# State-space loop: one product and one scan of 1024 columns in place of two of each over 512

## The chip, the cores and the metric

The kernel runs on all 8 cores of one Trainium2 chip. Each core computes two of the 16 sequences (256 tokens of 128 features each) through the whole program, without talking to the others. The metric is device time in microseconds (us) of the slowest core, the median of several runs. A core has TensorE (PE; its weight loads are called PEld), VectorE (DVE), ScalarE (ACT), GpSimd (POOL) and SyncE (SP), each with a queue of its own that it works off in order. They wait for each other on semaphores. TensorE writes into PSUM, which has 8 banks of 512 float32 columns in each of 128 partitions.

## The reference, cut to what matters

The program is eight stages, each followed by a layer norm over x plus the stage's output: four pairs of an attention-like and a feed-forward part. The change touches only the fifth, a selective state-space layer (Mamba) with 256 channels and 16 states per channel:

```python
def step(h, inp):                      # over the 256 tokens t
    d_t, B_t, C_t, x_t = inp
    dA = jnp.exp(d_t[..., None] * A)   # decay, per channel and state
    h = dA * h + (d_t * x_t)[..., None] * B_t[:, None, :]
    y = jnp.einsum('bdn,bn->bd', h, C_t)
    return (h, y)
_, ys = jax.lax.scan(step, h0, xs)
y = jnp.swapaxes(ys, 0, 1) + D * xt
y = y * silu(z)                        # then the output projection
```

## The kernel before, in words

The stages run one after the other; each is a block in which every engine has its own program, written out in order by hand. There is no scheduler: the order in the code is the order in each queue. Stage `m2` (`selective_scan`) is the one that is touched. Its channels lie on partitions in two halves of 128 (`NCH` = 2, index k), and the 2 x 256 tokens of a core's sequences side by side on 512 columns. The recurrence is solved state by state (`NST` = 16, index n) by a scan instruction along the columns. The decays at column 0 and column 256 are zero, so that each sequence starts afresh.

For each pair q = (n, k), 32 in all:

- PE spreads row n of B over the 128 partitions (`broadcast`, L1876), and likewise row n of C (L1879), once per n. B has banks 0 and 1 in turn, C banks 2 and 3.
- ACT writes the decays exp(delta * A) into a PSUM bank (L1844; bank 4 for k = 0, bank 7 for k = 1), and copies C from PSUM to SBUF, once per n (`cs`, L1850).
- DVE multiplies `dx` (delta times x) with B from PSUM into `dbu` (L1964), and then scans decays and `dbu` into the states `h` (L1974). The product of q + 1 stands ahead of the scan of q in its queue.
- POOL multiplies `h` with `cs` into `hc` (L1805). The very last one, q = 31, is done by DVE (L1978).
- PE adds `hc` into the output's bank 5 or 6 by a matmul with the identity (L1896; each shows as two records).

The rings are `RA` = 2 decay banks, `RD` = 3 buffers of `dbu`, `RH` = 4 of `h`, `RC` = 3 of `hc`, and 2 of `cs`. PE's queue holds, for each n, the broadcast of n + 2 and then the two sums of n. After the loop come `y` times silu(z) (DVE, L1984), the output projection and the layer norm. The semaphores that matter are `b_ps` and `c_ps` (B or C is in PSUM), `c_kept` (C is in SBUF), `dbu_done`, `dA_done`, `h_done`, `hc_done` and `sum_done`.

Of the kernel before, what the change touches and what calls it, by code (L numbers as in the profile page):

```python
# [186 lines left out]
class Program:  # L187
# [4 lines left out]
    def build(self):  # L192
        nc = self.nc
        with ExitStack() as c:
# [9 lines left out]
            self.act_pad = c.enter_context(nc.sbuf_tensor("act_pad", [P, 1], F32))  # L204
            self.ps = [c.enter_context(nc.psum_tensor(f"bank{i}", [P, 512], F32)) for i in range(8)]
            self.out_done = [nc.alloc_semaphore(name=f"out_done{s}") for s in range(S)]
# [1518 lines left out]
    def selective_scan(self, sb):  # L1725
# [4 lines left out]
        NB = NTOK  # L1730
        NQ = NST * NCH
# [35 lines left out]
        def main():  # L1767
            sz, xt, delta, dx, cv = (sb(n, [P, NCH, NB]) for n in ("sz", "xt", "delta", "dx", "cv"))
            bc, bc_hi, dbl = sb("bc", [64, NB], F32R), sb("bc_hi", [64, NB], F32R), sb("dbl", [P, NB])
            ab, en, rl, one, lw = (sb(n, [P, NCH, NB]) for n in ("abs", "en", "relu", "one", "log"))  # L1770
            dbu, h, hc, cs = (sb(n, [P, k, NB]) for n, k in (("dbu", RD), ("h", RH), ("hc", RC), ("cs", 2)))
# [18 lines left out]
            first_tap = sem("first_tap")  # L1790
            diag_done, last_read = sem("diagonal_ready"), sem("last_readout")
            y_done, chain, a_exp, a_neg = sem("gated_ready"), sem("dve_chain"), sem("a_exp"), sem("a_negated")
# [4 lines left out]
            def gpsimd(pool, ahead):  # L1797
                ahead(pool)
                for q in range(NQ - 1):
                    n = q // NCH  # L1800
                    pool.wait_ge(h_done, q + 1)
                    pool.wait_ge(c_kept, n + 1)
                    if q >= RC:
                        pool.wait_ge(sum_done, q - RC + 1)
                    pool.tensor_tensor(hc[:, q % RC, :], h[:, q % RH, :], cs[:, n % 2, :], ALU.mult).then_inc(hc_done, 1)  # L1805
                for s in range(S):
                    tail[s].pool(pool)

            def scalar(act, ahead):
# [27 lines left out]
                act.wait_ge(a_neg, 1)  # L1837
                for q in range(NQ):
                    n, k = divmod(q, NCH)
                    if q < NCH:  # L1840
                        act.wait_ge(dx_done, k + 1)
                    if q >= RA:
                        act.wait_ge(h_done, q - RA + 1)
                    act.activation(after_first(dA[q % RA]), after_first(delta[:, k, :]), ACT.Exp,  # L1844
                                   scale=am[:, k, n:n + 1]).then_inc(dA_done, 1)
                    if k == 0:
                        act.wait_ge(c_ps, n + 1)
                        if n >= 2:
                            act.wait_ge(hc_done, 2 * n - 2)
                        act.activation(cs[:, n % 2, :], ps[bC[n % 2]][:], ACT.Copy).then_inc(c_kept, 1)  # L1850
                for s in range(S):
                    tail[s].act(act)

            def tensor(pe, ahead):
# [4 lines left out]
                for k in range(NCH):  # L1859
                    self.keep_running(ps[bC[1]], 12)  # L1860
# [3 lines left out]
                self.keep_running(ps[bC[1]], 6)  # L1864
                pe.wait_ge(dt_kept, 1)
# [5 lines left out]
                def broadcast(n):  # L1871
                    if n >= 2:
                        pe.wait_ge(dbu_done, 2 * n - 2)
                    elif n == 1:
                        pe.wait_ge(bc_kept, 1)
                    nc.tensor.matmul(ps[bB[n % 2]][:], sel[:, n * P:(n + 1) * P], bc[:], start=True, stop=True).then_inc(b_ps, 1)  # L1876
                    if n >= 2:
                        pe.wait_ge(c_kept, n - 1)
                    nc.tensor.matmul(ps[bC[n % 2]][:], sel[:, (NST + n) * P:(NST + n + 1) * P], bc[:], start=True,  # L1879
                                     stop=True).then_inc(c_ps, 1)  # L1880

                broadcast(0)
                broadcast(1)
# [4 lines left out]
                for q in range(NQ):  # L1888
                    n, k = divmod(q, NCH)
                    if k == 0 and n + 2 < NST:  # L1890
                        broadcast(n + 2)
                    if q < NQ - 1:
                        pe.wait_ge(hc_done, q + 1)
                    else:
                        pe.wait_ge(last_read, 1)
                    nc.tensor.matmul(ps[bY[k]][:], self.idF[:], hc[:, q % RC, :], start=False,  # L1896
                                     stop=(n == NST - 1)).then_inc(sum_done, 1)
                for s in range(S):
                    tail[s].pe_residual()
                for k in range(NCH):  # L1900
                    for s in range(S):
# [5 lines left out]
                        if k == NCH - 1:  # L1907
                            m.then_inc(tail[s].y_ps, 1)
                self.keep_running(ps[bB[0]], 12)
                for s in range(S):  # L1910
                    tail[s].pe(pe)
                self.keep_running(ps[bB[0]], 8)

            def vector(dve, ahead):
# [30 lines left out]
                for k in range(NCH):  # L1945
                    dve.wait_ge(rl_done, k + 1)
                    dve.wait_ge(sp_step, k + 1)
                    v.memset(dA[k][:, 0:NB:T], 0.0)
                    v.tensor_tensor(rl[:, k, :], rl[:, k, :], one[:, k, :], ALU.add).then_inc(sp_step, 1)
                for k in range(NCH):  # L1950
# [6 lines left out]
                def inputs(q):  # L1957
                    n, k = divmod(q, NCH)
                    if q < NCH:
                        dve.wait_ge(dx_done, k + 1)  # L1960
                    dve.wait_ge(b_ps, n + 1)
                    if q >= RD:
                        dve.wait_ge(h_done, q - RD + 1)
                    v.tensor_tensor(dbu[:, q % RD, :], dx[:, k, :], ps[bB[n % 2]][:], ALU.mult).then_inc(dbu_done, 1)  # L1964

                inputs(0)
                for q in range(NQ):
                    if q + 1 < NQ:
                        inputs(q + 1)
                    dve.wait_ge(dbu_done, q + 1)  # L1970
                    dve.wait_ge(dA_done, q + 1)
                    if q >= RH:
                        dve.wait_ge(hc_done, q - RH + 1)
                    v.tensor_tensor_scan(h[:, q % RH, :], dA[q % RA], dbu[:, q % RD, :], 0.0, ALU.mult, ALU.add).then_inc(h_done, 1)  # L1974
                dve.wait_ge(c_kept, NST)
                dve.wait_ge(sum_done, NQ - RC)
                dve.wait_ge(h_done, NQ)
                v.tensor_tensor(hc[:, (NQ - 1) % RC, :], h[:, (NQ - 1) % RH, :], cs[:, (NST - 1) % 2, :],  # L1978
                                ALU.mult).then_inc(last_read, 1)
                for k in range(NCH):  # L1980
                    dve.wait_ge(sum_done, NQ - NCH + k + 1)
# [479 lines left out]
```

## Time and profile before

| what | value |
|---|---|
| median of 3 runs | 483.71 us (483.16 to 502.96) |
| span of the profiled execution, slowest core (core 1) | 480.7 us, 3.0 us under the median; the page gives no other time of that execution |
| spans of the 8 cores | 475.9 to 480.7 us |
| busy over the span | PE 434.6, DVE 384.9, ACT 234.1, POOL 201.9 us |
| first scan to the end of the last on core 1 | 297.80 to 351.97 us |
| DVE's waits in 297 to 352 us | 0.4 us in all, once, for PE's B |
| first gate product after the loop | 353.41 us |

A row of the timeline gives start and duration in us, the engine, the line of the kernel, what it writes and reads, and in brackets how long its engine had been idle before and who ended that. The duration of an instruction runs to the end of its pipeline, so that a successor which waits for nothing starts a little before that end; what an instruction costs its engine is the distance between starts. A matmul's end is modelled. The granted clock of TensorE is given as a share of 2.4 GHz: 1.00 is 2.4 GHz, 0.50 is 1.2 GHz. The critical chain that the page shows covers only the last few per cent of the span, not the loop, so the loop is read from the timeline and the waits.

### The profile page before, as it was taken

How to read it: one execution, taken by the hardware profiler on the slowest of the kernel's cores; microseconds unless marked ns; L12 is line 12 of the kernel's file. 1: busy time of each engine (PE TensorE's matmuls, PEld its weight loads, DVE VectorE, ACT ScalarE, POOL GpSimd, SP SyncE). 2: the span in 40 equal slices, each digit the busy share in tenths (PEclk: the TensorE clock that was granted, in tenths of full speed). 3: DMA queues.
4: the chain of work that ended last, by engine and by line, in shares of the span. 5: the costliest groups of instructions: out<-in, count | busy, mean ns of one | idle time of the engine just before them, and what ended most of it. 6: DMA issues, size and time to landing. Idle time of an engine off the chain costs nothing. (4 is left out here: it accounts for less than half of the span.)

```text
span 480.7 us, 6909 instructions; the slowest of 8 cores (475.9 to 480.7 us)
## 1 busy us (share of the span) xinstructions
PE 434.6 (90%) x2358; PEld 319.9 (67%) x2358; DVE 384.9 (80%) x761; ACT 234.1 (49%) x411; POOL 201.9 (42%) x188
## 2 busy tenths in 40 slices
PE   8989899879999998999999975988878999988894
PEld 6877556768898998877777742322246777766663
DVE  5987587759888855498888689999977988858895
ACT  3350964144444435277766286555515777523120
POOL 2883244245445422423664341777731455332101
PEclk9998999989999999989999995699999999999899
DMA  6830300320000000026230060000002230000000
GB/s 144 261 111 2 88 0 1 109 79 1 0 1 1 3 1 23 9 95 164 87 98 1 0 155 0 1 0 0 1 0 94 83 117 0 0 2 0 2 1 22
DMA packets 10875, 21.15 MB, mean 44 GB/s; under 512 B 3060, under 2 KB 5720, under 8 KB 10776
## 3 DMA queue, kind: packets, MB, share of 16 engines
q1 hardware_dynamic: 10376, 18.72, 13.0%
q0 software_dynamic: 320, 1.84, 1.7%
q8 instruction: 19, 0.31, 0.2%
q14 instruction: 16, 0.13, 0.1%
q10 hardware_dynamic: 144, 0.15, 0.1%
HBM read 20.44 MB, written 0.26 MB: 43 GB/s over the span
## 5 line engine op out<-in xcount | busy, mean ns | idle before, releaser
L1178 DVE TENSOR_TENSOR f_hl<-bank,f_hh 128x512 fp32r<-128x512 f32 x92 | 63.1, 689 | 3.9 <-ACT f_hh L918 1.5
L861 POOL TENSOR_TENSOR f_w_l<-f_w_in,f_w_h 128x1024 fp32r<-128x1024 f32 (+1 forms) x19 | 41.0, 2160 | 48.1 <-ACT f_w_h L884 48.1
L1169 DVE CAST f_hh<-bank 128x512 fp32r<-128x512 f32 x66 | 45.5, 689 | 10.1 <-ACT bank L907 8.7
L284 PE MATMUL bank<-still 128*128 128x256 bf16 x394 | 51.4, 284 | 1.4 <-POOL still L324 1.1
L1805 POOL TENSOR_TENSOR m_hc<-m_h,m_cs 128x512 f32<-128x512 f32 x31 | 39.4, 1270 | 24.3 <-DVE m_h L1974 24.3
L871 POOL TENSOR_TENSOR f_acc<-f_acc,f_tmp 128x512 f32<-128x512 f32 x20 | 25.8, 1290 | 50.4 <-DVE f_tmp L1140 50.4
L284 PEld LDWEIGHTS bank<-still 128*128 128x128 bf16 x394 | 39.4, 102 | 10.3 <-issue 3.1
L1896 PE MATMUL bank<-m_hc,idF 128*128 128x512 f32 x64 | 38.3, 697 | 8.6 <-POOL m_hc L1805 8.6
L1380 POOL TENSOR_TENSOR a_up_in<-a_up_in 128x256 f32<-128x256 f32 x32 | 23.9, 760 | 49.3 <-DVE a_up_in L1643 49.2
L62 PE MATMUL bank<-f_hh,f_w_h 128*128 128x512 f32 x92 | 40.7, 442 | 3.3 <-DVE f_hl L1178 3.3
L907 ACT ACTIVATE bank<-bank 128x512 f32<-128x512 f32 x52 | 30.1, 584 | 22.5 <-PE bank L963 22.5
L1974 DVE TENSOR_TENSOR_SCAN m_h<-bank,m_dbu 128x512 f32<-128x512 f32 x32 | 38.7, 1212 | 0.0
L64 PE MATMUL bank<-f_hl,f_w_h 128*128 128x512 f32 x92 | 36.4, 395 | 0.0
L63 PE MATMUL bank<-f_hh,f_w_l 128*128 128x512 f32 x92 | 36.2, 393 | 0.0
L1844 ACT ACTIVATE bank<-m_delta,m_a 128x510 f32<-128x510 f32 x32 | 22.1, 690 | 26.2 <-DVE m_h L1974 24.0
L907 ACT ACTIVATE bank<-bank,f_b 128x512 f32<-128x512 f32 x40 | 26.4, 661 | 15.6 <-PE bank L963 15.1
L1402 ACT ACTIVATE a_pt<-bank 128x512 f32<-128x512 f32 x32 | 18.7, 594 | 25.7 <-PE bank L1524 25.7
L1539 PE MATMUL bank<-a_va,a_pt 128*128 128x65 f32 x256 | 31.0, 275 | 0.0
L1539 PEld LDWEIGHTS bank<-a_va,a_pt 128*128 128x128 f32 x256 | 29.8, 192 | 0.9
L1896 PEld LDWEIGHTS bank<-m_hc,idF 128*128 128x128 f32 x64 | 10.8, 204 | 28.7 <-POOL m_hc L1805 25.1
L1654 DVE TENSOR_REDUCE a_negm<-bank 128x2 f32<-128x512 f32 x32 | 22.0, 689 | 6.4 <-PE bank L1498 5.9
L62 PEld LDWEIGHTS bank<-f_hh,f_w_h 128*128 128x128 f32 x92 | 17.4, 189 | 13.4 <-DVE f_hl L1178 5.5
(377 smaller groups left out, 1107.2 us busy)
## 6 DMA issues: line engine op xcount, KB each, us to landing
f_w_in<-in_f_w SPq DMA_DIRECT2D x19, 512.0 KB, 5.2
a_up_in<-in_a_up SPq DMA_DIRECT2D x5, 512.0 KB, 7.3
f_w_in<-in_f_w SPq DMA_DIRECT2D x8, 256.0 KB, 5.2
m_sel<-in_m_sel POOLq DMA_DIRECT2D x1, 1024.0 KB, 10.5
f_sel<-in_f_sel POOLq DMA_DIRECT2D x3, 256.0 KB, 8.5
a_fw_in<-in_f_w SPq DMA_DIRECT2D x1, 576.0 KB, 4.1
a_cs<-in_a_cs SPq DMA_DIRECT2D x2, 256.0 KB, 6.7
a_wout<-in_a_wout SPq DMA_DIRECT2D x1, 512.0 KB, 9.0
```

The costliest lines, as they stand in the source:

```text
L62: nc.tensor.matmul(out, wh, xh, start=start, stop=False)
L63: nc.tensor.matmul(out, wl, xh, start=False, stop=False)
L64: return nc.tensor.matmul(out, wh, xl, start=False, stop=stop)
L284: self.nc.tensor.matmul(bank[:, 0:T], self.still[:, 0:P], self.still[:], start=True, stop=True)
L861: pool.tensor_tensor(w_l[:, e % WR, :], w_in[:, e % RAW, :], w_h[:, e % WR, :].bitcast(F32), ALU.subtract).then_inc(w_low, 1)
L907: act.activation(hidden, hidden, act_fn, bias=b1[:, k:k + 1] if biases else 0.0).then_inc(h_act, 1)
L1169: v.tensor_copy(hh[:, k % HR, :], hidden).then_inc(h_high, 1)
L1178: v.tensor_tensor(hl[:, k % HR, :], hidden, hh[:, k % HR, :].bitcast(F32), ALU.subtract).then_inc(h_split, 1)
L1539: m = nc.tensor.matmul(out, pt[:, n % NP, k * T + t * P:k * T + (t + 1) * P], va[:, k, h, :], start=(k == 0), stop=(k == KC - 1))
L1805: pool.tensor_tensor(hc[:, q % RC, :], h[:, q % RH, :], cs[:, n % 2, :], ALU.mult).then_inc(hc_done, 1)
L1896: nc.tensor.matmul(ps[bY[k]][:], self.idF[:], hc[:, q % RC, :], start=False, stop=(n == NST - 1)).then_inc(sum_done, 1)
L1974: v.tensor_tensor_scan(h[:, q % RH, :], dA[q % RA], dbu[:, q % RD, :], 0.0, ALU.mult, ALU.add).then_inc(h_done, 1)
```

## The change

The 8 banks become one PSUM tensor, so that an access may run over two neighbours. The decays of both halves of a state lie in two neighbouring banks (0 and 1, or 2 and 3 in turn). One product (`dx` of both halves times the same B, read twice) and one scan of 1024 columns serve both halves, except that the last state is scanned in two halves. B and C have one bank each (4 and 7), so that a broadcast waits until the B (or C) before it has been read. PE issues broadcast n + 3 ahead of the sums of n, and at the start only broadcast 0 ahead of DVE's first product. The rings hold both halves: `dbu` 2, `h` 3, `hc` 2 states; `cs` 3. ACT does the two decays of a state and then the copy of C. The zero boundary columns are set by one memset in place of two.

```diff
-        RA, RD, RH, RC = 2, 3, 4, 3
+        RA, RD, RH, RC, RS = 2, 2, 3, 2, 3
...
-            bX, bZ, bDBL, bDP, bB, bC, bY = (4, 7), (5, 6), 0, (4, 7), (0, 1), (2, 3), (5, 6)
+            bX, bZ, bDBL, bDP, bB, bC, bY = (4, 7), (5, 6), 2, (0, 1), 4, 7, (5, 6)
-            dA = [ps[bank][:] for bank in bDP]
+            dA = [self.banks[:, r * NCH * NB:(r + 1) * NCH * NB] for r in range(RA)]
...
+                for n in range(NST):
+                    pool.wait_ge(h_done, n + 1)
+                    pool.wait_ge(c_kept, n + 1)
+                    for k in range(NCH if n < NST - 1 else 1):
+                        if n >= RC:
+                            pool.wait_ge(sum_done, NCH * (n - RC) + k + 1)
+                        pool.tensor_tensor(hc[:, n % RC, k, :], h[:, n % RH, k, :], cs[:, n % RS, :],
+                                           ALU.mult).then_inc(hc_done, 1)
...
+                for n in range(NST):
+                    if n >= RA:
+                        act.wait_ge(h_done, n - RA + 1)
+                    for k in range(NCH):
+                        if n == 0:
+                            act.wait_ge(dx_done, k + 1)
+                        act.activation(after_first(dA[n % RA][:, k * NB:(k + 1) * NB]), after_first(delta[:, k, :]), ACT.Exp,
+                                       scale=am[:, k, n:n + 1]).then_inc(dA_done, 1)
+                    act.wait_ge(c_ps, n + 1)
+                    if n >= RS:
+                        act.wait_ge(hc_done, NCH * (n - RS + 1))
+                    act.activation(cs[:, n % RS, :], ps[bC][:], ACT.Copy).then_inc(c_kept, 1)
...
                 def broadcast(n):
-                    if n >= 2:
-                        pe.wait_ge(dbu_done, 2 * n - 2)
+                    if n:
+                        pe.wait_ge(dbu_done, n)
+                    nc.tensor.matmul(ps[bB][:], sel[:, n * P:(n + 1) * P], bc[:], start=True, stop=True).then_inc(b_ps, 1)
+                    if n:
+                        pe.wait_ge(c_kept, n)
+                    nc.tensor.matmul(ps[bC][:], sel[:, (NST + n) * P:(NST + n + 1) * P], bc[:], start=True,
                                      stop=True).then_inc(c_ps, 1)
...
+                broadcast(1)
+                broadcast(2)
+                for n in range(NST):
+                    if n + 3 < NST:
+                        broadcast(n + 3)
+                    for k in range(NCH):
+                        if n < NST - 1 or k == 0:
+                            pe.wait_ge(hc_done, NCH * n + k + 1)
+                        else:
+                            pe.wait_ge(last_read, 1)
+                        nc.tensor.matmul(ps[bY[k]][:], self.idF[:], hc[:, n % RC, k, :], start=False,
+                                         stop=(n == NST - 1)).then_inc(sum_done, 1)
...
+                def inputs(n):
+                    if n == 0:
+                        dve.wait_ge(dx_done, NCH)
+                    dve.wait_ge(b_ps, n + 1)
+                    if n >= RD:
+                        dve.wait_ge(h_done, n - RD + 1)
+                    v.tensor_tensor(dbu[:, n % RD, :, :], dx[:], ps[bB].unsqueeze(1).broadcast_to([P, NCH, NB]),
+                                    ALU.mult).then_inc(dbu_done, 1)
...
                 inputs(0)
+                for n in range(NST):
+                    if n + 1 < NST:
+                        inputs(n + 1)
+                    dve.wait_ge(dbu_done, n + 1)
+                    dve.wait_ge(dA_done, NCH * (n + 1))
+                    if n >= RH:
+                        dve.wait_ge(hc_done, NCH * (n - RH + 1))
+                    if n < NST - 1:
+                        scan(n, slice(0, NCH))
+                    else:
+                        for k in range(NCH):
+                            scan(n, slice(k, k + 1))
```

**How the queues move.** In the rows below a scan is printed as `SCALAR_TENSOR_TENSOR`, and semaphores go by recycled names: `a0_v_projected1` is `b_ps`, `a0_v_projected0` is `dx_done`, `a0_latent_high0` and `a0_latent_high1` are `dA_done` and `dbu_done`, `a0_rope_products0` is `h_done`, `a0_rope_products1` is `hc_done`, `a0_latent_split1` is `c_kept`.

DVE's queue at the start of the loop, before:

```order
L1964 TENSOR_TENSOR m2_dbu<-m2_dx,bank0 128x512 [waits a0_v_projected1,a0_v_projected0] x2
L1974 SCALAR_TENSOR_TENSOR m2_h<-bank4,m2_dbu 128x512 [waits a0_latent_high0,a0_latent_high1]
L1964 TENSOR_TENSOR m2_dbu<-m2_dx,bank1 128x512 [waits a0_v_projected1]
L1974 SCALAR_TENSOR_TENSOR m2_h<-bank7,m2_dbu 128x512 [waits a0_latent_high0,a0_latent_high1]
L1964 TENSOR_TENSOR m2_dbu<-m2_dx,bank1 128x512 [waits a0_rope_products0,a0_v_projected1]
```

The same place with the change:

```order
L1964 TENSOR_TENSOR m2_dbu<-m2_dx,banks 128x1024 [waits a0_v_projected1,a0_v_projected0]
L1964 TENSOR_TENSOR m2_dbu<-m2_dx,banks 128x1024 [waits a0_v_projected1]
L1970 SCALAR_TENSOR_TENSOR m2_h<-banks,m2_dbu 128x1024 [waits a0_latent_high0,a0_latent_high1]
L1964 TENSOR_TENSOR m2_dbu<-m2_dx,banks 128x1024 [waits a0_rope_products0,a0_v_projected1]
L1970 SCALAR_TENSOR_TENSOR m2_h<-banks,m2_dbu 128x1024 [waits a0_latent_high0,a0_latent_high1]
```

The products of states 0 and 1 now both stand ahead of the first scan, and each needs a B of its own. The third product's wait for `h_done` is now for the scan right ahead of it in the queue (state 0); with `RD` = 3 halves it was for the scan before that one.

PE's queue at the start of the loop, before (the rows on L1887 are the matmuls of D and x, the output's first term):

```order
L1876 MATMUL bank0<-m2_bc,m2_sel 128x512 [waits a0_q_ready0]
L1879 MATMUL bank2<-m2_bc,m2_sel 128x512
L1876 MATMUL bank1<-m2_bc,m2_sel 128x512 [waits a0_xh_kept1]
L1879 MATMUL bank3<-m2_bc,m2_sel 128x512
L1887 MATMUL bank5<-m2_xt,m2_diag 128x512 [waits a0_v_ready1,a0_out_ready1]
L1887 MATMUL bank6<-m2_xt,m2_diag 128x512
L1876 MATMUL bank0<-m2_bc,m2_sel 128x512 [waits a0_latent_high1]
L1879 MATMUL bank2<-m2_bc,m2_sel 128x512 [waits a0_latent_split1]
L1896 MATMUL bank5<-m2_hc,idF 128x512 [waits a0_rope_products1]
L1896 MATMUL bank6<-m2_hc,idF 128x512 [waits a0_rope_products1]
```

And with the change:

```order
L1876 MATMUL banks<-m2_bc,m2_sel 128x512 [waits a0_q_ready0]
L1879 MATMUL banks<-m2_bc,m2_sel 128x512
L1886 MATMUL banks<-m2_xt,m2_diag 128x512 [waits a0_v_ready1,a0_out_ready1]
L1886 MATMUL banks<-m2_xt,m2_diag 128x512
L1876 MATMUL banks<-m2_bc,m2_sel 128x512 [waits a0_latent_high1]
L1879 MATMUL banks<-m2_bc,m2_sel 128x512 [waits a0_latent_split1]
```

B of state 1 waited for nothing that DVE does in the loop; now it waits for the first product (`dbu_done`). Two more pairs like the last two rows (states 2 and 3) follow before PE's first sums, each with both waits; before, there was one.

## Rows read from the trace of the kernel before

**Rows 1.** The page: its first line.
```profile
span 480.7 us, 6909 instructions; the slowest of 8 cores (475.9 to 480.7 us)
```

**Rows 2.** Groups by line, 297 to 352 us: shapes, count | busy us, mean ns | idle before.
```profile
L1974 DVE TENSOR_TENSOR_SCAN m_h<-bank,m_dbu 128x512 f32<-128x512 f32 x32 | 38.7, 1212 | 0.0
...
L1964 DVE TENSOR_TENSOR m_dbu<-m_dx,bank 128x512 f32<-128x512 f32 x32 | 21.0, 660 | 0.4 <-PE bank L1876 0.4
...
L1805 POOL TENSOR_TENSOR m_hc<-m_h,m_cs 128x512 f32<-128x512 f32 x31 | 39.4, 1270 | 24.3 <-DVE m_h L1974 24.3
...
L1844 ACT ACTIVATE bank<-m_delta,m_a 128x510 f32<-128x510 f32 x31 | 21.4, 690 | 24.1 <-DVE m_h L1974 24.0
```

**Rows 3.** Timeline of DVE: start us, duration us, engine, line; first scans.
```profile
297.80 1.22 DVE L1974 TENSOR_TENSOR_SCAN m_h<-bank,m_dbu 128x512 f32<-128x512 f32 x1
...
298.94 0.66 DVE L1964 TENSOR_TENSOR m_dbu<-m_dx,bank 128x512 f32<-128x512 f32 x1
...
299.51 1.22 DVE L1974 TENSOR_TENSOR_SCAN m_h<-bank,m_dbu 128x512 f32<-128x512 f32 x1
```

**Rows 4.** Timeline: first POOL product released by a scan.
```profile
299.16 1.27 POOL L1805 TENSOR_TENSOR m_hc<-m_h,m_cs 128x512 f32<-128x512 f32 x1 [10.61 <-DVE m_h L1974]
```

**Rows 5.** Timeline of DVE ahead of the loop: self-waits and none.
```profile
295.28 0.69 DVE L1953 TENSOR_TENSOR m_delta<-m_relu,m_log 128x512 f32<-128x512 f32 x1
296.00 0.69 DVE L1955 TENSOR_TENSOR m_dx<-m_delta,m_xt 128x512 f32<-128x512 f32 x1
296.61 1.28 DVE L1964 TENSOR_TENSOR m_dbu<-m_dx,bank 128x512 f32<-128x512 f32 x2
```

**Rows 6.** Groups by line, DVE, whole span: a product of 2048 columns.
```profile
L627 DVE TENSOR_TENSOR a_prod<-bank,a_ktok 128x2048 f32<-128x2048 f32 x3 | 6.7, 2284 | 0.2 <-ACT a_ktok L467 0.2
```

**Rows 7.** Timeline of PE in the loop: B broadcasts and a block of sums.
```profile
297.94 0.79 PE L1876 MATMUL bank<-m_bc,m_sel 64*128 64x512 f32 x1 [3.14 <-DVE m_dbu L1964]
...
300.48 3.78 PE L1896 MATMUL bank<-m_hc,idF 128*128 128x512 f32 x4 [1.32 <-POOL m_hc L1805]
...
304.19 0.79 PE L1876 MATMUL bank<-m_bc,m_sel 64*128 64x512 f32 x1
...
309.05 0.56 PE L1876 MATMUL bank<-m_bc,m_sel 64*128 64x512 f32 x1
...
311.69 0.49 PE L1876 MATMUL bank<-m_bc,m_sel 64*128 64x512 f32 x1
...
314.25 0.50 PE L1876 MATMUL bank<-m_bc,m_sel 64*128 64x512 f32 x1
```

**Rows 8.** Windows, core 1: PE, PEld, DVE, ACT, POOL busy us, PEclk, DMA, GB/s.
```profile
294.00:298.00 4.00, 0.86 (x2) 0.06 (x1) 3.93 (x8) 1.89 (x3) 0.00 (x0) 0.50 0.00 0
...
320.00:330.00 10.00, 8.27 (x19) 2.40 (x18) 10.00 (x13) 5.68 (x9) 7.62 (x6) 1.00 0.00 0
```

**Rows 9.** Timeline of PE on core 0: sums, before and after its clock rose.
```profile
298.90 3.78 PE L1896 MATMUL bank<-m_hc,idF 128*128 128x512 f32 x4 [1.32 <-POOL m_hc L1805]
...
303.45 1.99 PE L1896 MATMUL bank<-m_hc,idF 128*128 128x512 f32 x4
```

**Rows 10.** Timeline at the loop's end, DVE, POOL and PE.
```profile
349.64 2.33 DVE L1974 TENSOR_TENSOR_SCAN m_h<-bank,m_dbu 128x512 f32<-128x512 f32 x2
...
350.93 1.26 POOL L1805 TENSOR_TENSOR m_hc<-m_h,m_cs 128x512 f32<-128x512 f32 x1 [0.45 <-DVE m_h L1974]
...
352.10 0.69 DVE L1978 TENSOR_TENSOR m_hc<-m_h,m_cs 128x512 f32<-128x512 f32 x1
...
352.24 1.98 PE L1896 MATMUL bank<-m_hc,idF 128*128 128x512 f32 x4 [0.58 <-POOL m_hc L1805]
...
353.41 1.61 DVE L1984 TENSOR_TENSOR m_gated<-bank,m_sz 128x256 f32<-128x256 f32 x4 [0.62 <-PE bank L1896]
```

**Rows 11.** Timeline of DVE and POOL in a later stage, operands in SBUF.
```profile
430.44 1.83 POOL L2060 TENSOR_TENSOR a_prod<-a_q,a_kp 128x256 f32<-128x256 f32 x2 [4.34 <-ACT a_kp L2074]
430.74 0.95 DVE L2131 TENSOR_TENSOR a_prod<-a_q,a_kp 128x256 f32<-128x256 f32 x1
```

More of the change, by code:

```diff
@@ L204, in build @@
             self.act_pad = c.enter_context(nc.sbuf_tensor("act_pad", [P, 1], F32))
-            self.ps = [c.enter_context(nc.psum_tensor(f"bank{i}", [P, 512], F32)) for i in range(8)]
+            self.banks = c.enter_context(nc.psum_tensor("banks", [P, 8 * 512], F32))
+            self.ps = [self.banks[:, i * 512:(i + 1) * 512] for i in range(8)]
             self.out_done = [nc.alloc_semaphore(name=f"out_done{s}") for s in range(S)]
@@ L1770, in main @@
             ab, en, rl, one, lw = (sb(n, [P, NCH, NB]) for n in ("abs", "en", "relu", "one", "log"))
-            dbu, h, hc, cs = (sb(n, [P, k, NB]) for n, k in (("dbu", RD), ("h", RH), ("hc", RC), ("cs", 2)))
+            dbu, h, hc = (sb(n, [P, k, NCH, NB]) for n, k in (("dbu", RD), ("h", RH), ("hc", RC)))
+            cs = sb("cs", [P, RS, NB])
             y, diag, loads_exp = sb("gated", [P, NCH, NB]), sb("diag", [P, NCH, P]), sb("loads_exp", [P, 1])
-            bX, bZ, bDBL, bDP, bB, bC, bY = (4, 7), (5, 6), 0, (4, 7), (0, 1), (2, 3), (5, 6)
+            bX, bZ, bDBL, bDP, bB, bC, bY = (4, 7), (5, 6), 2, (0, 1), 4, 7, (5, 6)
             tail = [Tail(self, sb, s, ps[bank][:, 0:T], ps[bank][:, T:2 * T]) for s, bank in zip(range(S), (7, 4))]
-            dA = [ps[bank][:] for bank in bDP]
+            dA = [self.banks[:, r * NCH * NB:(r + 1) * NCH * NB] for r in range(RA)]
             def after_first(t):
@@ L1837, in scalar @@
                 act.wait_ge(a_neg, 1)
[L1838 to L1847, printed above, removed]
-                        if n >= 2:
-                            act.wait_ge(hc_done, 2 * n - 2)
-                        act.activation(cs[:, n % 2, :], ps[bC[n % 2]][:], ACT.Copy).then_inc(c_kept, 1)
+                act.wait_ge(bounds_set, 1)
+                for n in range(NST):
[10 more added lines that the diff above has]
+                    act.activation(cs[:, n % RS, :], ps[bC][:], ACT.Copy).then_inc(c_kept, 1)
                 for s in range(S):
@@ L1859, in tensor @@
                 for k in range(NCH):
-                    self.keep_running(ps[bC[1]], 12)
+                    self.keep_running(ps[3], 12)
                     pe.wait_ge(xt_done, k + 1)
@@ L1863, in tensor @@
                 m.then_inc(dbl_ps, 1)
-                self.keep_running(ps[bC[1]], 6)
+                self.keep_running(ps[3], 6)
                 pe.wait_ge(dt_kept, 1)
@@ L1871, in broadcast @@
                 def broadcast(n):
-                    if n >= 2:
-                        pe.wait_ge(dbu_done, 2 * n - 2)
[L1874 to L1879, printed above, removed]
+                    if n:
[4 more added lines that the diff above has]
+                    nc.tensor.matmul(ps[bC][:], sel[:, (NST + n) * P:(NST + n + 1) * P], bc[:], start=True,
                                      stop=True).then_inc(c_ps, 1)
                 broadcast(0)
-                broadcast(1)
                 pe.wait_ge(sz_done, NCH)
@@ L1887, in tensor @@
                     nc.tensor.matmul(ps[bY[k]][:], diag[:, k, :], xt[:, k, :], start=True, stop=False)
[L1888 to L1897, printed above, removed]
+                broadcast(1)
[10 more added lines that the diff above has]
+                                         stop=(n == NST - 1)).then_inc(sum_done, 1)
                 for s in range(S):
@@ L1908, in tensor @@
                             m.then_inc(tail[s].y_ps, 1)
-                self.keep_running(ps[bB[0]], 12)
+                self.keep_running(ps[0], 12)
                 for s in range(S):
                     tail[s].pe(pe)
-                self.keep_running(ps[bB[0]], 8)
+                self.keep_running(ps[0], 8)
             def vector(dve, ahead):
@@ L1947, in vector @@
                     dve.wait_ge(sp_step, k + 1)
-                    v.memset(dA[k][:, 0:NB:T], 0.0)
                     v.tensor_tensor(rl[:, k, :], rl[:, k, :], one[:, k, :], ALU.add).then_inc(sp_step, 1)
+                v.memset(self.banks[:, 0:RA * NCH * NB:T], 0.0).then_inc(bounds_set, 1)
                 for k in range(NCH):
@@ L1966, in vector @@
-                inputs(0)
[L1967 to L1974, printed above, removed]
+                    if n >= RD:
+                        dve.wait_ge(h_done, n - RD + 1)
@@ new lines, in inputs, with scan @@
+                    v.tensor_tensor(dbu[:, n % RD, :, :], dx[:], ps[bB].unsqueeze(1).broadcast_to([P, NCH, NB]),
+                                    ALU.mult).then_inc(dbu_done, 1)
+                def scan(n, channels):
+                    cols = slice(channels.start * NB, channels.stop * NB)
+                    state, driven = (t[:, r, :, :].rearrange("p k t -> p (k t)")[:, cols] for t, r in ((h, n % RH), (dbu, n % RD)))
+                    v.tensor_tensor_scan(state, dA[n % RA][:, cols], driven, 0.0, ALU.mult, ALU.add).then_inc(h_done, 1)
@@ L1975, in vector @@
                 dve.wait_ge(c_kept, NST)
-                dve.wait_ge(sum_done, NQ - RC)
-                dve.wait_ge(h_done, NQ)
-                v.tensor_tensor(hc[:, (NQ - 1) % RC, :], h[:, (NQ - 1) % RH, :], cs[:, (NST - 1) % 2, :],
+                dve.wait_ge(sum_done, NCH * (NST - RC))
+                dve.wait_ge(h_done, NST + 1)
+                v.tensor_tensor(hc[:, (NST - 1) % RC, NCH - 1, :], h[:, (NST - 1) % RH, NCH - 1, :], cs[:, (NST - 1) % RS, :],
                                 ALU.mult).then_inc(last_read, 1)
@@ L1980, in vector @@
                 for k in range(NCH):
-                    dve.wait_ge(sum_done, NQ - NCH + k + 1)
+                    dve.wait_ge(sum_done, NCH * (NST - 1) + k + 1)
                     for s in range(S):
```

16 lines of the change are left out of this document (1 added, 15 removed).

## The prediction

> **What bounds the kernel now.** I first read the page's head: the span is 480.7 us on the slowest core [rows 1]. The median run, 483.71, is 3.0 us longer; I take these 3.0 us as fixed, and so make every sum against the span and add it to the median. Next I asked for the groups by line in the stretch of the loop. DVE's 32 scans and 32 products (window 297 to 352 us) have next to no idle time ahead of them (0.0 and 0.4 us), while POOL and ACT each wait some 24 us for DVE's scans [rows 2]. DVE bounds the loop; the others follow it. The timeline gives what an instruction costs DVE: from start to start a scan takes 1.14 us and a product 0.57 us [rows 3], so 1.71 us for a half and 3.42 for a state. Their listed durations, 1.21 and 0.66, overlap the next start by some 0.08.
>
> PE comes second. The windows give the granted clock as 0.50 (1.2 GHz) where the loop begins and 1.00 (2.4 GHz) later [rows 8]. At the low level one state (B, C and two sums) takes PE 309.05 - 304.19 = 4.86 us, more than DVE's 3.42; at the high level 314.25 - 311.69 = 2.56, less [rows 7]. On this core the clock rose about 8.5 us after PE began to work without a break at 300.48 [rows 7], on core 0 within 4.6 us of 298.90 [rows 9]. Meanwhile PE fell behind, and that cost DVE its only wait, 0.35 us.
>
> **The change, part by part.** The columns on DVE stay the same: 32 x 512 through a product and a scan. What goes is the fixed part of each instruction.
>
> *Products.* One of 2048 columns takes 2.284 us [rows 6], one of 512 that starts after a wait 0.69 [rows 5], so a column costs (2.284 - 0.69) / 1536 = 1.04 ns and 512 of them 0.53. Of 0.57 from start to start 0.04 is fixed, and 16 products fewer save 16 x 0.04 = 0.6 us.
>
> *Scans.* No row shows a scan of another length. With two passes per column at the product's rate, 512 columns take 1.07, and 0.07 of 1.14 is fixed. Bounds: nothing (each half still pays) and 0.14 (twice that). I take 0.07, nearest to what the product shows for its kind: 15 scans fewer, 1.1 us. Together 1.7 us saved.
>
> *A new wait of DVE for itself.* With two buffers of `dbu`, the product of state n + 1 waits for the scan of n - 1, which stands right ahead of it. What that costs is seen just before the loop: without such a wait a product starts 0.08 before its predecessor's end (296.61, against 296.00 + 0.69 = 296.69); with one, 0.03 after it (296.00, against 295.28 + 0.69 = 295.97) [rows 5]. So 0.11 for each of 14 products (states 2 to 15): 1.5 us lost, which eats the saving. Bounds: nothing, and 0.14, what POOL needs from the scan's end at 299.02 to its start at 299.16 [rows 3, 4]. The Trainium skill ("VectorE: DVE Perf Modes", section on the DRAIN you can't avoid) says that a semaphore between chained DVE instructions costs nothing extra, since each empties the pipe anyway, and advises fewer instructions rather than fewer semaphores; by that the sum below would be +1.3 us in place of +2.8. The rows here speak against it: 0.61 from start to start without the wait, 0.72 with it.
>
> *The start.* The first product now waits for the second `dx`, right ahead of it: 0.11. It must finish before B of state 1 can be written over its bank, and the product of state 1 stands ahead of the first scan. At the low clock that B takes 0.79 us and starts 0.05 after the product's end (296.61 + 1.28 = 297.89, 297.94) [rows 5, 7]; with 0.03 to wake DVE and the 0.08 of overlap lost, 0.95 us in which DVE stands still. Later B's are covered: between two products lies a scan of 2.2 us, and B needs at most 0.79 of it. So the start costs 1.06. Up to the last scan: -1.7 + 1.5 + 1.06 = +0.8 us.
>
> *PE behind at the low clock.* With one bank, broadcast n + 3 can't run ahead of the product of n + 2, so PE's lead is shorter. Count the steps above from the second `dx`: product, wait for B, product, scan, product end at 6.8 us. Only then can PE take B of state 3, and from there it works without a break, at 4.86 per state. DVE asks for B of state 5 at 15.8 (two more states and a scan later). At the low clock PE would have it at 6.8 + 2 x 4.86 + 0.6 = 17.1; with the clock back after 8.5 us at 16.4, 0.6 late; with the clock back as on core 0, in time. I keep the 0.35 that is there now: no change, bounds -0.35 and +0.25.
>
> *ACT.* Two decays and the copy of C are some 2 us of ACT per 3.42 [rows 2]; a state's decays are released two scans ahead. Nothing. One memset in place of two: nothing, it lies far ahead of the first decay.
>
> *The end.* Now `y` starts at 353.41, 1.44 us after the last scan's end at 349.64 + 2.33 = 351.97 [rows 10]. POOL is done with all but one `hc` by then. With the change POOL gets both halves of state 14 at once. Let E be the end of that scan: POOL runs E + 0.14 to E + 2.68 (two of 1.27 [rows 4]), while the two scans of state 15 end at E + 2.25. DVE's own `hc` comes at E + 2.28 with both operands in SBUF. A later stage shows what that does: a DVE product (256 columns) that began 0.3 us into a POOL one took 0.95 us [rows 11], though 512 columns need only 0.69 [rows 5]. So DVE waits for POOL until E + 2.68 and takes 0.69 [rows 10], and POOL's last `hc` runs E + 3.37 to E + 4.64; its sum starts 0.05 later and `y` 1.17 after that (352.24, 353.41), at E + 5.86, which is 3.61 after the last scan. The end gets 3.61 - 1.44 = 2.2 us longer. If POOL goes first, 1.5. I take 2.2, since DVE is already waiting when POOL finishes.
>
> The sum: +0.8 + 2.2 = +3.0 us with the clock's wait unchanged, +2.6 without it on this core. I forecast +2.8: a span of 483.5, a median of **486.5 us**, 0.6% slower, far inside the 2% (9.7 us) that a measurement of this kernel tells from no change.
>
> **The rivals.**
>
> *A wash.* The self-waits cost nothing (-1.5), POOL goes first at the end (-0.7), and no clock wait is left (-0.35 on this core): 486.7 - 2.5 = 484.2, no slower than before. For it: the instructions saved are certain. Against it: both waits are in the rows [rows 5, 11]. Chance 0.22 for all or most of it.
>
> *Nothing saved.* An access over two banks, which no row shows, pays the fixed part once per bank: 1.7 us more, 488.2. The change would not do what it says. Against it: only that the columns of one product are one instruction. Chance 0.10.
>
> *PE's clock stays low or falls again; the slower side.* The place is PE's wait for the product ahead of each broadcast. If those pauses kept the clock at 0.50 all through the loop, PE's 4.86 per state would replace DVE's 3.42: 13 states x 1.44 = 19 us, about 505. It decides if the clock does not rise though PE, at the low level, has no pause left. Against it: in today's loop, with 4.86 against 3.42, it did rise [rows 7], and at the high level it pauses today as well (8.27 of 10 us busy) and stays at 1.00 [rows 8]. The Trainium skill ("TensorE: Matmul & The Clock Gate", section on psum-queue depth-cycling) tells of a kernel whose PE pauses between groups as it goes round its PSUM banks and so swings between both clock levels. That speaks against one bank each for B and C; the windows show full clock under pauses of this size [rows 8]. Chance 0.04 for the whole loop, 0.10 for one more slow stretch of some 8 us, which costs 8.5 x (1 - 3.42 / 4.86) = 2.5, or less by what B's lead covers: 487 to 489.
>
> **How the numbers follow.** The forecast has 0.52, the wash 0.22, nothing saved 0.10, one slow stretch 0.10, the whole loop slow 0.04, and 0.02 is for what I don't see. The range, 484.2 to 489.2, runs from the wash to the slow stretch; below lies half of the wash, above the loop that stays slow. Faster by over 2% would need 0.6 us off each state, more than all fixed parts together (0.11): 0.01. Slower by over 2%: 0.05. Within: 0.94.
>
> **What would show it.** In the profile after: 17 scans and 16 products, a long scan at about 2.28 us and a long product at 1.19; from product to product 3.42; no idle time longer than 0.1 inside the loop but one of about 0.9 us ahead of the second product, released by PE's B; POOL's `hc` in pairs; and some 3.6 us from the last scan's end to the first `y`. A start-to-start of 3.3 would say that the self-waits are free, 3.53 that nothing is saved. A wait for B in every state, or a granted clock of 0.50 after the first 15 us of the loop, would make the prediction wrong by the most.

## The result, and the profile after

The changed kernel takes 487.81 us (median, 486.0 to 488.64) against 483.44 for the kernel before in the same comparison: a ratio of 1.0093 (95% interval 1.0068 to 1.0119), 4.4 us slower. The forecast was +2.8 us (486.5), with a range of 484.2 to 489.2. The direction and the order are right, the size is not. Ratios are of the runs in the faster state alone; one of the four runs of the kernel before (502.96) was in the slower one, and the median of the other three is 483.16.

Every core tells the same story between two points that both kernels have: the start of the second `dx` ahead of the loop and the start of the first gate product `y` behind it. What follows `y` is unchanged (3.06 us to the layer norm's statistics in both).

| us, from timelines of DVE | before | after |
|---|---|---|
| second `dx` to first scan | 1.80 | 3.97 |
| first scan to the end of the last | 53.70 | 53.86 |
| end of the last scan to `y` | 1.44 | 3.22 |
| sum, core without a further wait for B in the loop | 56.95 | 61.05 |
| sum on core 1, with one | 57.41 | 62.30 |

The first row of after holds two half-state products more than that of before (two wide products ahead of the first scan in place of two halves), and the second row two less.

The page's first line of after, and DVE's timeline on its slowest core, 7 (start us, duration us, engine, line; in brackets the idle time before, and what ended it):

```profile
span 486.1 us, 6827 instructions; the slowest of 8 cores (480.4 to 486.1 us)
```

```profile
296.69 0.69 DVE L1956 TENSOR_TENSOR m_dx<-m_delta,m_xt 128x512 f32<-128x512 f32 x1
297.42 1.22 DVE L1964 TENSOR_TENSOR m_dbu<-m_dx,banks 128x1024 f32<-128x1024 f32 x1
299.52 1.22 DVE L1964 TENSOR_TENSOR m_dbu<-m_dx,banks 128x1024 f32<-128x1024 f32 x1 [0.88 <-PE banks L1876]
300.66 2.28 DVE L1970 TENSOR_TENSOR_SCAN m_h<-banks,m_dbu 128x1024 f32<-128x1024 f32 x1
303.05 1.22 DVE L1964 TENSOR_TENSOR m_dbu<-m_dx,banks 128x1024 f32<-128x1024 f32 x1
304.18 2.28 DVE L1970 TENSOR_TENSOR_SCAN m_h<-banks,m_dbu 128x1024 f32<-128x1024 f32 x1
306.57 1.22 DVE L1964 TENSOR_TENSOR m_dbu<-m_dx,banks 128x1024 f32<-128x1024 f32 x1
...
314.70 1.22 DVE L1964 TENSOR_TENSOR m_dbu<-m_dx,banks 128x1024 f32<-128x1024 f32 x1 [1.18 <-PE banks L1876]
```

The wait of 0.88 us for B ahead of the second product is there as forecast. From product to product it is 306.57 - 303.05 = 3.52 us where two halves had taken 3.42 [rows 3]. The scan is as long as forecast, 2.28. But the next product starts 303.05 - (300.66 + 2.28) = 0.11 us after the scan's end, not 0.03, and it takes 1.22, not 1.19. The last row is a second wait for B, which three of eight cores have (1.18 to 1.36 us); before, three had one wait in the loop, of 0.24 to 0.35.

The end of the loop on the same core, DVE, POOL and PE:

```profile
351.09 4.51 DVE L1970 TENSOR_TENSOR_SCAN m_h<-banks,m_dbu 128x1024 f32<-128x1024 f32 x3
353.45 4.15 POOL L1806 TENSOR_TENSOR m_hc<-m_h,m_cs 128x512 f32<-128x512 f32 x3 [1.02 <-DVE m_h L1970]
355.73 0.75 DVE L1988 TENSOR_TENSOR m_hc<-m_h,m_cs 128x512 f32<-128x512 f32 x1
357.65 1.99 PE L1897 MATMUL banks<-m_hc,idF 128*128 128x512 f32 x4 [0.54 <-POOL m_hc L1806]
358.82 1.61 DVE L1994 TENSOR_TENSOR m_gated<-banks,m_sz 128x256 f32<-128x256 f32 x4 [2.34 <-PE banks L1897]
```

Against [rows 10]: POOL has three products in a row at the end, the last scan is over at 355.60, `y` comes 3.22 us later, and DVE idles 2.34 us of it (0.62 before).

PE and its clock in the stretch, core 7 (windows: PE, PEld, DVE, ACT, POOL busy us with counts, granted clock, DMA share, GB/s):

```profile
304.32 0.79 PE L1876 MATMUL banks<-m_bc,m_sel 64*128 64x512 f32 x1 [2.31 <-DVE m_dbu L1964]
...
309.27 0.79 PE L1876 MATMUL banks<-m_bc,m_sel 64*128 64x512 f32 x1
...
314.13 0.53 PE L1876 MATMUL banks<-m_bc,m_sel 64*128 64x512 f32 x1
```

```profile
312.00:314.00 2.00, 2.00 (x3) 0.34 (x1) 1.52 (x1) 0.45 (x1) 0.97 (x2) 0.50 0.00 0
314.00:316.00 2.00, 2.00 (x6) 1.01 (x6) 1.30 (x2) 1.45 (x3) 2.00 (x2) 0.94 0.00 0
320.00:330.00 10.00, 8.23 (x18) 2.95 (x17) 9.69 (x7) 4.90 (x9) 6.95 (x6) 1.00 0.00 0
```

PE works without a break from 304.32, at 4.95 and 4.86 us per state, and the clock is back at 2.4 GHz only at 314, too late for the B that DVE wanted at 313.5. From then on it stays at 1.00 under PE's pauses. The second wait goes with the late clock: by windows of 1 us it is back some 17.6 to 17.9 us after the second `dx` on the three cores that have the wait, and 11.8 to 12.9 us after it on the five that have none, as on core 0 (second `dx` at 294.72):

```profile
306.00:308.00 2.00, 2.00 (x5) 0.59 (x4) 2.00 (x1) 0.34 (x1) 1.08 (x1) 0.87 0.04 8
308.00:310.00 2.00, 2.00 (x6) 0.65 (x4) 1.90 (x3) 1.81 (x3) 1.90 (x2) 1.00 0.00 0
```

### The profile page after: what moved, and what is told of

Same layout as the page of the kernel before. It is cut to its first block and busy times, and to the rows that moved or that the text cites. A ratio compares the mean times of both kernels' runs of the same rounds, so it can differ in the third digit from the quotient of the medians.

```text
span 486.1 us, 6827 instructions; the slowest of 8 cores (480.4 to 486.1 us)
## 1 busy us (share of the span) xinstructions
PE 433.9 (89%) x2358; PEld 319.7 (66%) x2358; DVE 384.8 (79%) x729; ACT 233.0 (48%) x411; POOL 201.8 (42%) x188
## 5 line engine op out<-in xcount | busy, mean ns | idle before, releaser
L1179 DVE TENSOR_TENSOR f_hl<-banks,f_hh 128x512 fp32r<-128x512 f32 x92 | 63.1, 689 | 3.9 <-ACT f_hh L919 1.5
L285 PE MATMUL banks<-still 128*128 128x256 bf16 x394 | 52.4, 288 | 1.5 <-POOL still L325 1.1
L1170 DVE CAST f_hh<-banks 128x512 fp32r<-128x512 f32 x66 | 45.5, 689 | 9.6 <-ACT banks L908 8.3
L285 PEld LDWEIGHTS banks<-still 128*128 128x128 bf16 x394 | 40.0, 103 | 10.9 <-issue 3.2
L62 PE MATMUL banks<-f_hh,f_w_h 128*128 128x512 f32 x92 | 40.5, 440 | 3.6 <-DVE f_hl L1179 3.6
L1897 PE MATMUL banks<-m_hc,idF 128*128 128x512 f32 x64 | 35.9, 682 | 2.5 <-POOL m_hc L1806 2.3
L1970 DVE TENSOR_TENSOR_SCAN m_h<-banks,m_dbu 128x1024 f32<-128x1024 f32 (+1 forms) x17 | 36.5, 2155 | 0.0
L64 PE MATMUL banks<-f_hl,f_w_h 128*128 128x512 f32 x92 | 36.1, 393 | 0.0
L63 PE MATMUL banks<-f_hh,f_w_l 128*128 128x512 f32 x92 | 36.0, 391 | 0.0
L1540 PE MATMUL banks<-a_va,a_pt 128*128 128x65 f32 x256 | 30.9, 275 | 0.0
## 6 DMA issues: line engine op xcount, KB each, us to landing
m_sel<-in_m_sel POOLq DMA_DIRECT2D x1, 1024.0 KB, 10.6
```

Source lines behind the costliest of these rows:

```text
L62: nc.tensor.matmul(out, wh, xh, start=start, stop=False)
L63: nc.tensor.matmul(out, wl, xh, start=False, stop=False)
L64: return nc.tensor.matmul(out, wh, xl, start=False, stop=stop)
L285: self.nc.tensor.matmul(bank[:, 0:T], self.still[:, 0:P], self.still[:], start=True, stop=True)
L1170: v.tensor_copy(hh[:, k % HR, :], hidden).then_inc(h_high, 1)
L1179: v.tensor_tensor(hl[:, k % HR, :], hidden, hh[:, k % HR, :].bitcast(F32), ALU.subtract).then_inc(h_split, 1)
```

## The experiments

"Sum" below is again the time from the second `dx` to `y`, on a core without a further wait for B. Times of one run each are given for order only; what these experiments show is read from their traces.

**1. A third buffer of `dbu`.**

```diff
-        RA, RD, RH, RC, RS = 2, 2, 3, 2, 3
+        RA, RD, RH, RC, RS = 2, 3, 3, 2, 3
```

> The changed kernel with three buffers of dbu in place of two, so that a product no longer waits for the scan right ahead of it on DVE. Theory A (that self-wait costs 0.21 us in each of 14 states, twice what was forecast, and the merged instructions did save their fixed part): from product to product 3.31 us in place of 3.53, from the second dx to the first y 61.05 - 14 x 0.215 = 58.0 us on a core without a late clock, and a time about 3 us below the changed kernel's, near 484.8. Rival B (a wide instruction over two banks pays the fixed part twice, the self-wait costs 0.11 as forecast): 3.42 from product to product, 1.5 us gained. Rival C (a self-wait is free, since each instruction empties the pipe anyway): 3.53, nothing gained.

Measured: 485.98 us, a ratio to the kernel before of 1.0055 (1.0032 to 1.0078). DVE on core 0:

```profile
318.58 1.19 DVE L1964 TENSOR_TENSOR m_dbu<-m_dx,banks 128x1024 f32<-128x1024 f32 x1
319.69 2.28 DVE L1970 TENSOR_TENSOR_SCAN m_h<-banks,m_dbu 128x1024 f32<-128x1024 f32 x1
321.89 1.19 DVE L1964 TENSOR_TENSOR m_dbu<-m_dx,banks 128x1024 f32<-128x1024 f32 x1
```

From product to product 3.31 us, the sum 58.07 where 58.0 was expected. Theory A holds: the wide instructions saved 0.11 us per state against 3.42, and the self-wait cost 0.21. B and C fall. But the time fell by 1.8 us, not by 3. With 3.31 us per state DVE runs into PE's low clock harder: six of eight cores now wait a second time for B, and five of them a third time, as core 1 does:

```profile
309.79 1.22 DVE L1964 TENSOR_TENSOR m_dbu<-m_dx,banks 128x1024 f32<-128x1024 f32 x1 [0.54 <-PE banks L1876]
310.93 2.28 DVE L1970 TENSOR_TENSOR_SCAN m_h<-banks,m_dbu 128x1024 f32<-128x1024 f32 x1
314.45 1.22 DVE L1964 TENSOR_TENSOR m_dbu<-m_dx,banks 128x1024 f32<-128x1024 f32 x1 [1.25 <-PE banks L1876]
```

**2. The same, with every scan in halves** (in `vector`; the waits on `h_done` count two per state):

```diff
-                    if n < NST - 1:
-                        scan(n, slice(0, NCH))
-                    else:
-                        for k in range(NCH):
-                            scan(n, slice(k, k + 1))
+                    for k in range(NCH):
+                        scan(n, slice(k, k + 1))
```

> As rd3, but every scan is done as two of 512 columns again; POOL still waits for both halves of a state. If the merged scan saves 0.08 us (theory A): from product to product 3.39 us, 0.08 above rd3, so 1.1 us more in the loop. If it saves nothing (rival B): the same as rd3. What then is left of rd3's distance to 3.42 is the merged product's saving.

Measured (one run, 485.42 us; core 0):

```profile
320.83 1.19 DVE L1964 TENSOR_TENSOR m_dbu<-m_dx,banks 128x1024 f32<-128x1024 f32 x1
321.94 2.33 DVE L1970 TENSOR_TENSOR_SCAN m_h<-banks,m_dbu 128x512 f32<-128x512 f32 x2
324.19 1.19 DVE L1964 TENSOR_TENSOR m_dbu<-m_dx,banks 128x1024 f32<-128x1024 f32 x1
```

3.36 from product to product: one long scan saves 0.05 against two that stand next to each other (2.20 and 2.25 from start to start), a little less than the 0.07 forecast and the 0.08 expected here. The other 0.06 up to 3.42 are 0.03 from the merged product (1.11 in place of 2 x 0.57) and 0.03 from two scans now standing next to each other (2.25 in place of 2 x 1.14). The sum is 58.79 on core 0. Cores with up to 59.1 have one product held for some 0.2 us by PE's B, as on core 1, where that B ends at 305.28 and the product starts at 305.32; core 7, with the late clock, has 60.84.

**3. The self-wait in the kernel before.** The cost that the change adds, put alone into the old loop, 30 times:

```diff
-        RA, RD, RH, RC = 2, 3, 4, 3
+        RA, RD, RH, RC = 2, 2, 4, 3
```

> The kernel before with two buffers of dbu in place of three: each product of 512 columns then waits for the scan right ahead of it, 30 times, and nothing else changes. If such a self-wait costs 0.21 us whatever the width: from product to product 1.92 us in place of 1.71, the loop 30 x 0.21 = 6.4 us longer, from the second dx to the first y 56.95 to 63.3. If it costs 0.11 as forecast: 60.2. If it is free: 56.95.

Measured: 489.50 us (482.05 beside it). DVE on core 0:

```profile
298.98 0.69 DVE L1964 TENSOR_TENSOR m_dbu<-m_dx,bank 128x512 f32<-128x512 f32 x1
299.58 1.22 DVE L1974 TENSOR_TENSOR_SCAN m_h<-bank,m_dbu 128x512 f32<-128x512 f32 x1
300.90 0.69 DVE L1964 TENSOR_TENSOR m_dbu<-m_dx,bank 128x512 f32<-128x512 f32 x1
```

1.92 from product to product and a sum of 63.32 on five cores: 6.37 more than before, 0.21 for each of 30. (On the three others it is 64.16 to 64.27: `y` waits some 1.5 us for PE's last sums in place of 0.62, and the clock has fallen there, on core 1 to 0.50 from 354 to 356 us.) Each product starts 0.10 us after the scan's end and takes 0.69 in place of 0.66. The Trainium skill ("VectorE: DVE Perf Modes", section on the DRAIN you can't avoid) has a semaphore between chained DVE instructions cost nothing extra. This trace disagrees: here it costs 0.21 us, twice the 0.11 that merging saves per state.

**4. The order of the product's two waits.**

```diff
-                    dve.wait_ge(b_ps, n + 1)
                     if n >= RD:
                         dve.wait_ge(h_done, n - RD + 1)
+                    dve.wait_ge(b_ps, n + 1)
```

> The changed kernel with the product's two waits in the other order in the code (the scan first, B second). The product starts 0.11 us after the scan's end, where dx starts 0.03 after delta's. Theory 1: this is the scan's own end (its result comes later than a product's): no change, 3.53 from product to product. Theory 2: the wait for the scan stands as an instruction of its own ahead of the product, which is taken up only afterwards; with the other wait there, 3.45, and 14 x 0.08 = 1.1 us gained.

Measured (one run, 487.07 us; core 0):

```profile
319.15 1.22 DVE L1964 TENSOR_TENSOR m_dbu<-m_dx,banks 128x1024 f32<-128x1024 f32 x1
320.29 2.28 DVE L1970 TENSOR_TENSOR_SCAN m_h<-banks,m_dbu 128x1024 f32<-128x1024 f32 x1
322.60 1.22 DVE L1964 TENSOR_TENSOR m_dbu<-m_dx,banks 128x1024 f32<-128x1024 f32 x1
```

3.45, the product 0.03 after the scan's end, the sum 60.06 (1.0 less). Theory 2 holds: with two waits, the later one in the code becomes an instruction of its own. The trace shows it on line 1963 of core 7, first in the changed kernel (where that line waits for the scan), then here (where it waits for B); after the count stand duration in ns and first and last start:

```profile
L1963 DVEq EVENT_SEMAPHORE  x14: 21/21/21, 303.0 to 349.9; - x14
```

```profile
L1963 DVEq EVENT_SEMAPHORE  x15: 21/21/21, 295.5 to 345.1; - x15
```

The kernel before has such instructions as well, on its core 1:

```profile
L1963 DVEq EVENT_SEMAPHORE  x29: 21/21/21, 299.1 to 347.5; - x29
```

There they cost DVE nothing: the first product behind one starts at 300.65, before the listed end of the scan ahead of it (299.51 + 1.22 = 300.73 [rows 3]), as the scan that they wait for is not the one right ahead. So the extra instruction costs something only where the scan it waits for has just ended.

So of 0.21 us, 0.07 is the scan's wait in an instruction of its own; 0.11 is what the forecast had (0.08 of overlap lost and 0.03 to wake); and 0.03 is the product that shows its full length.

**5. The second B in a bank of its own at the start** (B of state 0 in bank 4, later B's in bank 7, C in bank 4 once the first product has read it):

```diff
+                def spread_b(n):
+                    if n >= 2:
+                        pe.wait_ge(dbu_done, n)
+                    nc.tensor.matmul(ps[bB[min(n, 1)]][:], sel[:, n * P:(n + 1) * P], bc[:], start=True,
+                                     stop=True).then_inc(b_ps, 1)
...
+                    if n == 0:
+                        pe.wait_ge(dbu_done, 1)
+                    else:
+                        pe.wait_ge(c_kept, n)
```

> The changed kernel with B of state 0 in bank 4 and B of state 1 in bank 7 ahead of the loop, and C in bank 4 once the first product has read it; later B's stay in bank 7. If the wait ahead of the second product comes from the one bank of B: it goes (0.88 to under 0.1 us), from the second dx to the first scan 3.97 becomes 3.1, and the whole stretch to the first y is 0.9 shorter. Rival: something else holds the second product (the wake-up after the first, PE's order), and half of the wait or more stays.

Measured (one run, 486.49 us; core 0):

```profile
293.02 0.69 DVE L1965 TENSOR_TENSOR m_dx<-m_delta,m_xt 128x512 f32<-128x512 f32 x1
293.75 2.35 DVE L1973 TENSOR_TENSOR m_dbu<-m_dx,banks 128x1024 f32<-128x1024 f32 x2
296.01 2.28 DVE L1979 TENSOR_TENSOR_SCAN m_h<-banks,m_dbu 128x1024 f32<-128x1024 f32 x1
```

The wait is gone, the first scan comes 2.99 us after the second `dx`, and the sum is 60.07 to 60.09 on all eight cores, 0.98 less. The one bank of B was the cause. No core has a second wait in this trace; the clock was back early on every core, and one trace can't tell whether the edit had a part in that.

**6. State 14 scanned in halves**, so that POOL can start on it sooner:

```diff
-                    pool.wait_ge(h_done, n + 1)
...
+                        if n < NST - 2:
+                            pool.wait_ge(h_done, n + 1)
+                        else:
+                            pool.wait_ge(h_done, NST - 2 + NCH * (n - NST + 2) + k + 1)
...
-                    if n < NST - 1:
+                    if n < NST - 2:
```

> The changed kernel with state 14 scanned in halves as state 15 is, so that POOL can begin with the first half of state 14 some 1.1 us sooner. If the longer end (3.22 us from the last scan's end to the first y, before 1.44) comes from POOL, which gets two products at once and has a third behind them: 3.22 becomes about 1.8 to 2.0, the loop gets 0.08 longer, 1.2 gained. Rival (the end is set by DVE's own last product, which is held while POOL works, or by PE's sums): less than 0.4 gained.

Measured (one run, 484.76 us; core 0):

```profile
345.41 4.56 DVE L1973 TENSOR_TENSOR_SCAN m_h<-banks,m_dbu 128x512 f32<-128x512 f32 x4
350.10 0.92 DVE L1991 TENSOR_TENSOR m_hc<-m_h,m_cs 128x512 f32<-128x512 f32 x1
351.69 1.61 DVE L1997 TENSOR_TENSOR m_gated<-banks,m_sz 128x256 f32<-128x256 f32 x4 [0.67 <-PE banks L1900]
```

1.72 from the last scan's end (349.97) to `y`, the sum 59.60, 1.45 less (one core has the second wait, 1.16 us). The longer end came from POOL's queue.

**7. All three together** (1, 5 and 6).

> The changed kernel with all three: three buffers of dbu, the second B in a bank of its own at the start, state 14 scanned in halves. If the three gains are of three separate waits they add up: from the second dx to the first y 61.05 - 3.0 - 1.0 - 1.45 = 55.6 us on a core without a late clock, where the kernel before has 56.95; a median some 1 to 1.5 us below the kernel before. Rival: with 3.31 us per state PE at the low clock (4.86) falls behind sooner, and waits for B of up to 1.8 us on the cores whose clock comes back late eat the gain: no faster than before.

Measured: 481.34 us, a ratio to the kernel before of 0.9963 (0.9950 to 0.9976): 1.8 us faster than the kernel before, with the lowest median here (experiment 8's 481.46 is not told from it). The sum is 55.86, where 55.6 was expected; the end takes 1.93 us where experiment 6 had 1.72. In both, DVE's last product ends 0.55 us after POOL's last one and `y` follows 0.67 later; what is longer is POOL's remaining work after the last scan (on core 0, 0.71 us where experiment 6 had 0.50). Five of eight cores still wait for B, 0.26 to 1.69 us in all, and the wait grows with the clock's delay: none where it is back some 10.6 to 10.9 us after the second `dx`, 0.26 to 0.54 at 11.7 to 12.6, and 1.69 at 16.4.

**8. The clock: short matmuls on zeros in PE's idle time ahead of the loop**, alone, with the three, and in the kernel before (there into bank 3 for the first ten):

```diff
+                self.keep_running(ps[4], 10)
                 pe.wait_ge(bc_low, 1)
...
+                self.keep_running(ps[bY[1]], 44)
                 for k in range(NCH):
                     nc.tensor.matmul(ps[bY[k]][:], diag[:, k, :], xt[:, k, :], start=True, stop=False)
```

> The changed kernel with the 10 + 44 short matmuls alone. If the waits for B at the start come from the granted clock of 0.50: the first falls from 0.88 to some 0.6 us (a B of 0.50 in place of 0.79), the second (1.2 to 1.4 on three of eight cores) is gone on all. Rival: the clock falls again in PE's gaps between the first broadcasts; then both waits stay.

> As the kernel with all three, and 10 + 44 short matmuls on zeros in PE's idle time ahead of the loop, so that its clock does not fall there. If the late clock is the rest: 55.6 us on every core, no wait for B anywhere, a median 0.5 to 1.5 us below that with all three. Rival: PE's pauses at the loop's start let the clock fall all the same, or the short matmuls hold up B; then it is no better.

> The kernel before with the same short matmuls. Its only wait for B in the loop (0.24 to 0.35 us on three of eight cores) should go, and nothing else: a time within 0.3 us of the kernel before. If it gains more, the clock costs that kernel something that the loop's waits don't show.

Measured: 486.88 us alone (one run); with the three 481.46, a ratio of 0.9985 (0.9967 to 1.0002), no better than without; in the kernel before 0.9993 (0.9979 to 1.0006). Two expectations missed: with the three, seven of eight cores still wait for B, though only 0.24 to 0.53 us; and in the kernel before the wait is not gone, two cores have one of 0.22. The kernel with the short matmuls alone, core 6:

```profile
296.00:298.00 2.00, 0.42 (x2) 0.17 (x2) 1.74 (x2) 1.44 (x4) 0.00 (x0) 1.00 0.00 0
298.00:300.00 2.00, 0.92 (x3) 0.43 (x4) 1.63 (x2) 1.46 (x3) 0.00 (x0) 0.97 0.00 0
300.00:302.00 2.00, 0.69 (x2) 0.00 (x0) 1.90 (x2) 0.17 (x1) 0.07 (x1) 0.50 0.00 0
```

The clock is at 1.00 when the loop begins, and the first wait for B is 0.59 us on all cores in place of 0.88, as expected: the low clock had made it 0.29 us longer. Then, after two windows in which PE was busy for 0.42 and 0.92 us, it falls to 0.50 in the middle of the first broadcasts, and it does so on all eight cores, 4.1 to 6.3 us after the second `dx`. The second wait stands on this core (1.39), whose clock is back last, near 313.5, and not on the seven others. That says little for the short matmuls: seven cores are without it in experiment 6 too, where none were added. Both the theory and its rival are half right: the waits go with the low clock, but the clock also falls in the loop's own start.

## Why the prediction was right or wrong

- *The fixed parts.* Right: 1.7 us forecast. What is left over on core 0 of experiment 1 is 56.95 + 1.11 (start) + 1.78 (end) - 58.07 = 1.77. The starts there agree: 0.03 saved by each of 16 products and 0.08 by each of 15 scans make 1.7.
- *A new wait of DVE for itself.* The step that failed, by its size: 61.05 - 58.07 = 2.98 us, 0.21 for each of 14, not 1.5. I priced it from the `dx` after `delta` [rows 5], a product that waits for one semaphore. The new wait is a second one on its instruction, and it follows a scan. A row nearer to it was in my hands: DVE's own `hc` starts at 352.10, 0.13 after the end of the last scan at 351.97 [rows 10]; I read it only as the end of the loop. I also left out that the product after it shows its full length. The upper bound I set (0.14 each, 2.0 us in all) was too low as well.
- *The start.* Right: 1.06 us forecast; measured 0.12 for the first product and 0.99 for B, 1.11 in all.
- *PE behind at the low clock.* The mechanism was right (B of state 5, at the low clock some 1.3 us late), the bound too narrow: on core 7 the clock was back only 9.8 us after PE began to work without a break, so the wait was 1.18, with 1.36 the worst on any core, where I kept 0.35 and allowed 0.25 more. In the sum such a core lies 1.1 to 1.3 us above the others, before 0.35 to 0.5.
- *The end.* Right in kind: 2.2 us forecast, 1.78 measured. POOL begins 0.08 us after the scan (353.45, against 351.09 + 2.28 = 353.37), not 0.14, and DVE's product holds up its last one by some 0.4 (4.15 for three, where two take 2.50 and one 1.27), not 0.69.
- *The sum.* On a core without a late clock: -1.77 + 2.98 + 1.11 + 1.78 = +4.10, where +3.0 was forecast. It closes by construction, since the 1.77 is what was left over. The time lies in the range partly by luck: the end cost 0.4 less than forecast, and the range reached 489.2 on account of another rival, a further slow stretch of the clock. Core 1, with a late clock in both kernels, moved by 62.30 - 57.41 = 4.9; the time's 4.4 lies between.
- *What would show it.* I wrote that 3.53 from product to product would say that nothing was saved. It was 3.52, and that reading was wrong: 0.11 was saved and 0.21 lost. One pitch can't tell a saving from a cost; experiments 1 and 3 could.
- *The rivals.* The wash fell with experiment 3 (self-waits are not free), nothing saved with experiments 1 and 2. The clock did not stay low through the loop; it came back on every core, on three of them late enough to cost a second wait.

## What to carry to other kernels

Merging instructions on the bounding engine saves only their fixed parts, here 0.11 us per state, and a ring that loses a buffer by it can cost more: count, for each wait, how many instructions of the same engine lie between the writer and the waiter. With none it cost 0.21 us here; with two, a product and a scan, it cost nothing. Price a wait from a row with the same predecessor and the same number of waits; where one instruction waits for two semaphores, the one that comes last should not be the one that stands by itself. When work comes in lumps of two, look at the first and the last lump: nothing covers the ends.

## What the runs showed of the hardware

- A DVE product that waits for the scan right ahead of it starts 0.10 to 0.11 us after its end if that wait is an instruction of its own, and 0.03 if it sits on the product (experiments 3 and 4).
- A scan of 1024 columns over two neighbouring PSUM banks shows no cost of the second bank: 2.28 us long against 1.22 for 512 columns, so 1.06 for 512 more, less than the 1.14 that a scan of 512 takes from start to start [rows 3].
- TensorE's clock, held at 2.4 GHz up to the loop by short matmuls, fell to 1.2 GHz at the loop's start on all eight cores, 4.1 to 6.3 us after the second `dx` (experiment 8).
